# A macaron block on one core: one pass of the feed-forward over both batch elements

### Which function is being tuned?

```python
def _L0_ffn_ref(x, w_gate_up, w_proj):
    wq_gu = ternary_quant(w_gate_up)
    gu = jnp.einsum('bsd,hd->bsh', x, wq_gu)
    gate, up = jnp.split(gu, 2, axis=-1)
    h = jax.nn.silu(gate) * up
    hn = rms_norm(h)
    wq_p = ternary_quant(w_proj)
    return jnp.einsum('bsh,dh->bsd', hn, wq_p)
...
x = x + 0.5 * _L0_ffn_ref(_layernorm(x, axis=-1), L0_ffn_w_gate_up, L0_ffn_w_proj)
x = x + _L0_attn_ref(_layernorm(x, axis=-1), L0_attn_w_qkv, L0_attn_w_out)
x = x + 0.5 * _L0_ffn_ref(_layernorm(x, axis=-1), L0_ffn_w_gate_up, L0_ffn_w_proj)
```

### What does the change do?

The function ffn now handles both elements in one pass of four phases, one for each half of each element. The eight up products of a phase are followed, after the third, fourth, sixth and eighth, by the down product of one tile of the phase before; the last phase's four down products follow at the end. The squares of four tiles go into four columns of one bank and are turned into scales at once. The rests hT_lo of hidden tiles 2, 4 and 6 of each phase are made on GpSimd, those of the other five on VectorE; h has three buffers instead of two. The layer-norm steps are put at new places. The core of the diff (of the signals, the ScalarE part and the lines taken out, which stand above, only a little is shown):

```diff
-    ff_h = sb("ff_h", [P, 2, HALF], f32)
+    ff_h = sb("ff_h", [P, 3, HALF], f32)
...
-    EXECS = [(b, l) for l in (0, 1, 2, 3) for b in range(B)]
-    following = dict(zip(EXECS, EXECS[1:]))
-
-    def late_banks(b, f):
-
-        return (2, 3) if (b, f) == (B - 1, 1) else (6, 7)
+    PHASES = [(b, half) for b in range(B) for half in range(NHALF)]
+    NS = len(PHASES) * FT
+    AFTER_UP = {2: 0, 3: 1, 5: 2, 7: 3}
+    SQUARES_AFTER = 2
+    POOL_LO = (2, 4, 6)
+    N_POOL_LO = len(POOL_LO)
+    END_BANKS = [(4, 6, 7, 5), (4, 2, 3, 5)]
+
+    def lo_by_pool(s):
+
+        return s // FT * N_POOL_LO + sum(ht < s % FT for ht in POOL_LO)
 
...
-            def ffn(b, f, l):
+            def ffn(f, l):
+                def lo(s):
+
+                    pool.wait_ge(h_hi_done.sem, h_hi_done.in_head(f, s + 1))
+                    at = (slice(None), s // FT % NHALF, s % FT, slice(None))
+                    nc.gpsimd.tensor_tensor(hT_lo[at], ff_h[:, s % 3, :], fl(hT_hi[at]), ALU.subtract).then_inc(h_lo_pool.sem, 1)
+
...
+                def rsqrt_rms(phase):
+
+                    pool.wait_ge(ms_ready.sem, ms_ready.in_head(f, phase + 1))
+                    tiles = slice(phase % NHALF * TPH, (phase % NHALF + 1) * TPH)
+                    nc.gpsimd.tensor_tensor(inv05[:, tiles], ms4[:, tiles], neg_half[:, tiles], ALU.pow).then_inc(inv_ready.sem, 1)
+
+                rsqrt_ln(0, l, 1)
                 for s in range(NS):
-                    if s == FT + 1:
...
+                    phase, ht = s // FT, s % FT
+                    if phase and ht == SQUARES_AFTER:
+                        rsqrt_rms(phase - 1)
+                    if ht in POOL_LO:
+                        lo(s)
+                    if ht:
                         sum_squares(s)
...
+                    if (f, phase, ht) == (1, 1, 4):
...
-                for t in range(TPH, TT):
-                    rsqrt_rms(t)
+                rsqrt_rms(len(PHASES) - 1)
...
+                    elif ht and phase:
+                        act.wait_ge(sq_added.sem, sq_added.in_head(f, phase * (FT - 1)))
...
-                    nc.vector.tensor_tensor(ff_h[:, s % 2, :], bank[2 * (s % 2) + 1], ff_s[:, s % 2, :],
+                    dve.wait_ge(up_ready.sem, up_ready.in_head(f, s + 1))
+
+                    dve.wait_ge(silu_done.sem, silu_done.in_head(f, s + 1))
+                    if s >= 3:
+                        if (s - 3) % FT in POOL_LO:
+                            dve.wait_ge(h_lo_pool.sem, h_lo_pool.in_head(f, lo_by_pool(s - 3) + 1))
+                        else:
+                            dve.wait_ge(h_lo_done.sem, h_lo_done.in_head(f, s - 3 - lo_by_pool(s - 3) + 1))
+                    nc.vector.tensor_tensor(ff_h[:, s % 3, :], bank[2 * (s % 2) + 1], ff_s[:, s % 2, :],
                                             ALU.mult).then_inc(h_ready.sem, 1)
 
...
-                banks = DOWN_BANK + list(late_banks(b, f))
-
...
+                def mean_squares(phase):
+
+                    dve.wait_ge(sq_psum.sem, sq_psum.in_head(f, phase + 1))
+                    tiles = slice(phase % NHALF * TPH, (phase % NHALF + 1) * TPH)
+                    nc.vector.tensor_scalar(ms4[:, tiles], bank[5][:, D:D + TPH], 4.0 / FF, 4 * RMS_EPS, ALU.mult, ALU.add).then_inc(ms_ready.sem, 1)
+
+                def add(phase, j):
+                    b, half = PHASES[phase]
+                    t = half * TPH + j
+                    src = bank[END_BANKS[f][j] if phase == len(PHASES) - 1 else 4 + j % 2]
+                    dve.wait_ge(inv_ready.sem, inv_ready.in_head(f, phase + 1))
+                    dve.wait_ge(down_ready.sem, down_ready.in_head(f, phase * TPH + j + 1))
+                    nc.vector.scalar_tensor_tensor(X[:, b, t, :], src[:, 0:D], inv05[:, t:t + 1], X[:, b, t, :],
                                                    ALU.mult, ALU.add).then_inc(x_added.sem, 1)
                     ln_statistics(b, l + 1, t)
...
+                ln_variance(0, l, 1)
                 for s in range(NS):
+                    phase, ht = s // FT, s % FT
                     product(s)
-                    if s:
+                    if s and (s - 1) % FT not in POOL_LO:
                         lo(s - 1)
...
+                    if phase:
+                        if ht == SQUARES_AFTER:
+                            mean_squares(phase - 1)
+                        if ht in (4, 5, 7):
+                            add(phase - 1, (4, 5, 7).index(ht))
+                    if phase > 1 and ht == 1:
+                        add(phase - 2, 3)
+                    if phase == 0 and ht == 0:
+                        ln_normalise(0, l, 1)
...
+                    if phase in (1, 2):
+                        if ht == 2:
+                            ln_variance(1, l, phase - 1)
+                        if ht == 3:
+                            ln_normalise(1, l, phase - 1)
+                        if ht == 6:
+                            ln_lo(1, l, phase - 1)
+                    if phase == 2 and ht == 4:
+                        ln_variance(0, l + 1, 0)
+                    if phase == 2 and ht == 7:
+                        ln_normalise(0, l + 1, 0)
...
                 lo(NS - 1)
-                if (b, f) == (B - 1, 0):
+                add(len(PHASES) - 2, 3)
+                if f == 0:
...
+                else:
                     expert_weights_lo(0)
-                down(1)
+                mean_squares(len(PHASES) - 1)
+                for j in range(TPH):
+                    add(len(PHASES) - 1, j)
+                    if f and j == 1:
+                        expert_weights_lo(1)
 
...
                 def up(s):
-                    g, half, ht = f * NS + s, s // FT, s % FT
+                    phase, ht = s // FT, s % FT
+                    b, half = PHASES[phase]
...
-                banks = DOWN_BANK + list(late_banks(b, f))
...
+                def squares(phase):
+
+                    pe.wait_ge(sq_added.sem, sq_added.in_head(f, (phase + 1) * (FT - 1)))
+                    if phase:
+                        pe.wait_ge(x_added.sem, x_added.before(0, l) + TPH * phase)
+                    for j in range(TPH):
+                        last = nc.tensor.matmul(bank[5][:, D + j:D + j + 1], sq_sum[:, phase % NHALF, (FT - 1) % 2, j * P:(j + 1) * P], ones,
+                                                start=True, stop=True)
+                    last.then_inc(sq_psum.sem, 1)
+
+                def down(phase, j):
+                    n, half, rows = phase * TPH + j, phase % NHALF, slice(j * P, (j + 1) * P)
+                    to = bank[4 + j % 2]
+                    if phase == len(PHASES) - 1:
+                        to = bank[END_BANKS[f][j]]
+                        if j == 1 and f == 0:
+                            x_ready(0, l + 1, 1)
+                    if n >= 2 and (phase < len(PHASES) - 1 or j == 0):
+                        pe.wait_ge(x_added.sem, x_added.before(0, l) + n - 1)
+                    if (END_BANKS[f][j] if phase == len(PHASES) - 1 else 4 + j % 2) == 5:
+                        pe.wait_ge(ms_ready.sem, ms_ready.in_head(f, phase + 1))
+                    for ht in range(FT):
+                        if j == 0:
+                            s = phase * FT + ht
+                            if ht in POOL_LO:
+                                pe.wait_ge(h_lo_pool.sem, h_lo_pool.in_head(f, lo_by_pool(s) + 1))
+                            else:
+                                pe.wait_ge(h_lo_done.sem, h_lo_done.in_head(f, s - lo_by_pool(s) + 1))
+                        nc.tensor.matmul(to[:, 0:D], hT_hi[:, half, ht, rows], WpT[:, ht, :], start=ht == 0, stop=False)
+                        last = nc.tensor.matmul(to[:, 0:D], hT_lo[:, half, ht, rows], WpT[:, ht, :], start=False, stop=ht == FT - 1)
+                    last.then_inc(down_ready.sem, 1)
 
                 for s in range(NS):
+                    phase, ht = s // FT, s % FT
                     up(s)
-                    if s == 2:
-                        if b or f:
-                            pe.wait_ge(x_added.sem, x_added.before(b, l))
-                        transpose_x(b, l, 1)
-                    if s == FT + 1:
-                        down(0)
-                    if (b, f) == (0, 1) and s == 6:
-                        x_ready(b, l, 1)
+                    if phase == 0 and ht == 2:
+                        if f:
+                            pe.wait_ge(x_added.sem, x_added.before(0, l))
+                        transpose_x(0, l, 1)
+                    if phase in (1, 2) and ht == 5:
+                        if f and phase == 1:
+                            pe.wait_ge(l_step.sem, 5)
+                        transpose_x(1, l, phase - 1)
+                    if phase == 3 and ht == 2:
+                        transpose_x(0, l + 1, 0)
+                    if phase == 3 and ht == 6:
+                        x_ready(0, l + 1, 0)
+                        transpose_x(0, l + 1, 1)
```

(156 more changed lines are left out.)

77 lines of the change are left out of this document (19 added, 58 removed).

### Where does the old version spend its time?

How to read it: one execution, slowest core, us unless ns; L and a number is a source line. 1 busy time by engine, 2 the same in 40 slices (tenths; PEclk the granted TensorE clock), 3 DMA queues, 4 the chain that set the end, 5 groups by cost and what they waited for, 6 DMA issues and landing times.

```text
span 1811.6 us, 26885 instructions
## 1 busy us (share of the span) xinstructions
PE 1675.4 (92%) x9403; PEld 976.0 (54%) x9403; DVE 1318.4 (73%) x2493; ACT 1224.6 (68%) x1892; POOL 1081.9 (60%) x727
## 2 busy tenths in 40 slices
PE   0988689999999999999999999988889998999998
PEld 0565345555555555555555555545454564766565
DVE  7877657777777777777776777777866768877666
ACT  6645778898888988888988888864535342325432
POOL 0344768888888888888888888862532222332222
PEclk9999899999999999999999999999999999999999
DMA  8100558887888878778878778880002200001001
GB/s 276 47 1 18 94 100 151 135 139 145 149 143 160 143 136 162 130 144 169 137 135 148 139 133 157 135 141 5 1 22 78 85 19 1 1 0 36 18 10 47
DMA packets 580507, 176.14 MB, mean 97 GB/s; under 512 B 543243, under 2 KB 579350, under 8 KB 579734
## 3 DMA queue, kind: packets, MB, share of 16 engines
q1 hardware_dynamic: 580374, 174.43, 50.5%
HBM read 38.04 MB, written 2.10 MB: 22 GB/s over the span
## 4 chain that ended last, share of the span: by engine, by line
PE 71%; DVE 11%; ACT 2%; issue 1%; POOL 1%; SPq 0%; DMA 0%; DVEq 0%; ACTq 0%
PE banks L1749 23%; PE banks L1750 22%; PE banks L1751 22%; DVE XN L1168 1%; DVE hT_lo L1320 1%; DVE X L1613 1%; PE banks L1839 1%; PE banks L1840 1%; DVE ff_h L1315 1%; DVE mo_h L1601 1%; DVE stats L1137 1%; DVE nmax L1433 1%; DVE x L1174 1%; PE banks L2047 1%; PE banks L1886 0%
## 5 line engine op out<-in xcount | busy, mean ns | idle before, releaser
L719 POOL TENSOR_TENSOR Pl<-Pm,Ph 128x1024 f16<-128x1024 f32 x256 | 546.3, 2134 | 52.3 <-ACT Ph L936 51.4
L926 ACT ACTIVATE Pm<-banks,nbias,s_scale 128x1024 f32<-128x1024 f32 x256 | 308.1, 1203 | 136.0 <-DVE nbias L1435 135.7
L1433 DVE TENSOR_REDUCE nmax<-banks 128x1 f32<-128x1024 f32 x256 | 312.6, 1221 | 111.8 <-PE banks L1751 110.7
L936 ACT ACTIVATE Ph<-Pm 128x1024 f16<-128x1024 f32 x256 | 268.3, 1048 | 1.2
L698 POOL TENSOR_TENSOR rp_b<-rp_s,rope 128x512 f32<-128x512 f32 x128 | 162.8, 1273 | 146.9 <-ACT rp_s L903 146.9
L1472 DVE SCALAR_TENSOR_TENSOR X<-banks,rinv,X 128x256 f32<-128x256 f32 x256 | 112.7, 479 | 157.3 <-PE banks L1751 157.3
L772 POOL TENSOR_TENSOR mT_lo<-mo_h,mT_hi 128x512 f16<-128x512 f32 x72 | 83.8, 1164 | 221.6 <-ACT mT_hi L1038 221.5
L1749 PE MATMUL banks<-QK_hi 128*128 128x512 f16 x512 | 197.0, 385 | 6.8 <-DVE QK_lo L1509 2.7
L1749 PE MATMUL banks<-PT_hi,V_hi 128*128 128x512 f16 x512 | 194.8, 380 | 3.6 <-DMA PT_lo<-Pl 3.6
L1750 PE MATMUL banks<-QK_lo,QK_hi 128*128 128x512 f16 x512 | 195.3, 381 | 0.0
L1751 PE MATMUL banks<-QK_hi,QK_lo 128*128 128x512 f16 x512 | 195.0, 381 | 0.0
(11 more groups left out here) (245 smaller groups left out, 4199.9 us busy)
## 6 DMA issues: line engine op xcount, KB each, us to landing
moe_raw<-in_L_ffn_W SPq DMA_DIRECT2D x72, 128.0 KB, 2.3
w_all<-in_L_attn_w_qkv SPq DMA_DIRECT2D x3, 2048.0 KB, 16.5
a_raw<-in_L_attn_w_qkv SPq DMA_DIRECT2D x24, 256.0 KB, 3.1
PT_hi<-Ph SPq DMA_TRANSPOSE x256, 3.4
PT_lo<-Pl SPq DMA_TRANSPOSE x256, 3.4
xpos<-in_t_xpos SPq DMA_DIRECT2D x4, 1024.0 KB, 5.6
raw_gu<-in_L_ffn_w_gate_up SPq DMA_DIRECT2D x2, 1024.0 KB, 7.2
X<-in_L_attn_x SPq DMA_DIRECT2D x2, 1024.0 KB, 13.3
```

The lines of the kernel that those rows point to most:

```text
L719: nc.gpsimd.tensor_tensor(Pl[:, z % 4, :], Pm[:, k, :], Ph[:, z % 4, :], ALU.subtract).then_inc(pl_done.sem, 1)
L926: nc.scalar.activation(Pm[:, k, :], two_banks[z % 2][:], ACT.Exp, bias=nbias[:, z:z + 1], scale=s_scale[:], accum_out=rsum[:, z:z + 1]).th ...
L936: nc.scalar.activation(Ph[:, z % 4, :], Pm[:, (base * SLOTS + z) % 3, :], copy).then_inc(ph_done.sem, 1)
L1433: nc.vector.tensor_reduce(nmax[:, z:z + 1], two_banks[z % 2][:], AX, ALU.max, negate=True).then_inc(max_done.sem, 1)
```

### How long did it take before?

| | us |
|---|---|
| median time of the kernel | 1815.03 |
| the profiled execution's own time | 1813.41 |
| its span in the trace | 1811.6 |
| TensorE busy | 1675.4 |
| VectorE busy | 1318.4 |
| ScalarE busy | 1224.6 |
| GpSimd busy | 1081.9 |
| first feed-forward: start of its first up product, end of its last down block | 51.19, 166.19 |
| second feed-forward: the same | 1236.01, 1355.24 |

### What was predicted before the run?

TensorE was taken to set the pace in both feed-forward executions, losing time to waits and a lowered clock. Gains of 13 and 16 us, rather less for the clock, were summed as 1815 less 27: 1788 us, range 1776 to 1801.

### What happened to the run time?

The edit saved 1.2% of the run time.

The kernel after takes 1792.05 us (median of four runs, 1790.9 to 1793.83) against 1815.00 us: a ratio of 0.9879, 95% interval 0.9862 to 0.9896, so 23 us less. The profiled execution took 1790.9 us with a span of 1788.8 us.

What follows compares the result with a forecast made beforehand.

Steps and rivals of the forecast that it cites:

- That TensorE sets the pace and loses time because VectorE is full beside the up products and idle beside the down block: Feed-forward executions of 115.00 and 119.00 us: TensorE works some 101 us of each; waits, clock and weight transposes cost 18 and 22.
- A lower clock after such waits: In a down block of 10.90 us, TensorE's clock was 0.73 after a 19.20 us stretch with 14.56 us of work.
- 97 us of work for TensorE at full clock: Per feed-forward execution: thirty-two up products at about 1.75 us, four down blocks at 8.50 us, and the transposes.
- About 102 us for each execution, 13 and 16 us gained, 27 in all after a little off for the clock: Both feed-forward executions, from 115.00 and 119.00 us, were expected at about 102 us; rather less gain if the clock still dips.
- The move of 12 of 32 low subtractions to GpSimd as a relief, from 93 to 82 us of VectorE's time: In feed-forward, moving 12 subtractions of 1008 ns each was to cut VectorE's work from 93 to about 82 us.
- The first half at 17 to 18 us, bound by VectorE: The first feed-forward half has no down products to mix in, so it takes 17 to 18 us instead of 15.
- A wait of 1 to 2 us at the last down block: At the end of feed-forward the last down block stays exposed, with a wait of 1 to 2 us before it.
- The rest of the kernel unmoved: Everything outside the two feed-forward executions was expected not to move.
- The strongest way to the other side: GpSimd's late subtractions hold up VectorE's products and the squares: half of 24, at 1.3 us, gives 1831 us; slower had 0.04.

### Why was the prediction right, and where it was not?

The main cause is the spreading of the down products between up products, together with the additions that follow them. With them put back into one block, and nothing else changed, the kernel took 1821.24 us instead of 1792.05, 29.2 us more than the new kernel; with all low subtractions (those that make hT_lo) on VectorE in both, 1807.8 against 1785.27 us, 22.5 us. These runs also split the 23 us of the whole change: the single pass, the third buffer and the squares of four tiles at once give about 7 us (1807.8 us, against 1814.94 for the kernel before in the same series), the spreading 22.5 us, and the move of 12 low subtractions to GpSimd takes 6.8 us back (1785.27 to 1792.05).

- **That TensorE sets the pace and loses time because VectorE is full beside the up products and idle beside the down block**: right. TensorE's time without work fell from 31.3 to 14.2 us over both executions. A lower clock after such waits was named as part of the loss, and it was: 5.4 us of the gain are shorter busy times of the same products, at a granted clock of 1.00 and 0.98 instead of 0.97.
- **97 us of work for TensorE at full clock**: right. It measured 97.99 and 99.33 us, and 97.08 and 97.31 us in the variant with all subtractions on VectorE, at a clock of 1.00.
- **About 102 us for each execution, 13 and 16 us gained, 27 in all after a little off for the clock**: the traces show 103.84 and 107.71 us, 11.2 and 11.5 us gained. (From 119 to 102 are 17 us, not 16.) The second is the term that was mis-sized: that execution keeps waits of 2.10 us for a norm of later weights, of 1.80 us for GpSimd's sum of squares and of 1.79 us before the expert weights, and its clock stayed at 0.98.
- **The move of 12 of 32 low subtractions to GpSimd as a relief, from 93 to 82 us of VectorE's time**: this step failed, and that VectorE's busy time came out near it, 85.02 and 82.49 us, was luck. With all 32 subtractions on VectorE it was only 86.56 and 88.70 us, so the move itself took off 1.5 and 6.2 us and not the 12 us that 12 subtractions at their mean of 1008 ns come to; the rest of the fall is there without it. And the variant without the move was 6.8 us faster. GpSimd's instructions stretch VectorE's on SBUF, which the prediction left out: given 12 idle subtractions of the same size on GpSimd per execution, VectorE was busy for 97.09 instead of 86.56 us in the first execution, and the kernel went from 1785.27 to 1804.89 us. If real subtractions on GpSimd cost as much as idle ones, the relief gives back about 12.8 of these 19.6 us, by estimate, and 6.8 us remain as a loss.
- **No word on the squares of four tiles at once**: a gap. They were worth 10.8 us beside GpSimd's low subtractions: with the scale made tile by tile, VectorE waited 15.6 us in the first execution for GpSimd's scale, against 1.1 us. That the sum came near is in part luck: a gain of about 7 us that it did not count (the single pass, the third buffer and these squares) and a loss of 6.8 us that it did not count nearly cancel.
- **The first half at 17 to 18 us, bound by VectorE**: too long; the second half's first up product starts 15.9 us after the first half's. **A wait of 1 to 2 us at the last down block**: 0.55 us in the first execution, 1.79 us in the second.
- **The rest of the kernel unmoved**: right, attention 1069.8 and 1068.8 us, what follows 456.4 and 457.6 us.

The strongest way to the other side, GpSimd's subtractions coming late in its order and holding up others, has its sign right: they do cost. Both ways are in the traces. Stretching is shown by the idle work, with which no wait for GpSimd grew in the first execution. Lateness is seen in the new kernel, where VectorE waits 6.9 us in the first execution for GpSimd's step of the layer norm and TensorE 1.80 us in the second for its sum of squares; with all subtractions on VectorE these were 4.8 us and nothing. How the 6.8 us divide between the two was not told apart.

### What carries over to other kernels?

Where two engines are full in turn, put a piece of the one's work between pieces of the other's; here that gave back waits and clock together. Before work is moved from VectorE to GpSimd, count the net change of VectorE's busy time and not the price of what is moved: here 12 us were counted for each execution, and 1.5 and 6.2 us came, because GpSimd's instructions stretch those of VectorE that stay and read SBUF only. A short step on an engine that works in order, with another engine waiting for it, is better made once for four tiles and early than four times at the moment of need; how much of the 10.8 us is the four at once, and how much the earliness, was not told apart.

### What did the runs show of the hardware?

- With all low subtractions on VectorE, one of 128x512, with two SBUF inputs, took from 672 to 1745 ns in one execution; 18 of 32 took at most 0.68 us, and each longer one ran while GpSimd was in an instruction. The product with one input in PSUM, in the variant with idle work on GpSimd, took 666 to 693 ns. With GpSimd busy 65 instead of 48 us of an execution, the mean of the first rose from 952 to 1071 ns. GpSimd's busy time alone does not set it: with 12 of the 32 made on GpSimd the mean on VectorE was 1060 ns with GpSimd busy for 62 us, and 852 ns with it busy for 65 us where scales were made tile by tile.
- The Trainium skill, "Trainium Architecture — The Big Picture", section "What this means for kernel authors", calls the SBUF port pair of these two engines an exclusive lock rather than a split of bandwidth. The traces agree. In these lines of the variant with all low subtractions on VectorE (start and duration in us) the instruction that starts first keeps its time, and the other one is longer: 1.65 us for a subtraction behind a sum of GpSimd, against 0.68 us where the subtraction is first, and then 1.58 instead of 1.28 us for the sum.

```profile
73.85 1.28 POOL L684 TENSOR_TENSOR sq_sum<-sq_sum,ff_sq 128x512 f32<-128x512 f32 x1 [2.41 <-ACT ff_sq L882]
74.03 1.65 DVE L1339 TENSOR_TENSOR hT_lo<-ff_h,hT_hi 128x512 fp32r<-128x512 f32 x1
...
77.92 0.68 DVE L1339 TENSOR_TENSOR hT_lo<-ff_h,hT_hi 128x512 fp32r<-128x512 f32 x1
78.17 1.58 POOL L684 TENSOR_TENSOR sq_sum<-sq_sum,ff_sq 128x512 f32<-128x512 f32 x1 [1.30 <-ACT ff_sq L882]
```

- TensorE's waits came with a lower clock. In the kernel with the down products in a block, with 29.4 us without work over both executions, the granted clock of an execution was 0.94 and 0.92, and the same products took 212.19 us; in the new kernel, with 14.2 us without work, it was 1.00 and 0.98, and they took 197.32 us.
